# Shared-expert pairs between the last steps of a decoder layer's pair pipeline, and buffers and PSUM banks in another order

## The chip, the core and the metric

The kernel runs on one core of a Trainium2 chip. The metric is the device time of one execution in microseconds, median of several. Work runs on five engines, each with its own instruction queue: TensorE (PE; its weight loads are shown as PEld), VectorE (DVE), ScalarE (ACT), GpSimd (POOL) and SyncE (SP, which here only issues DMAs). They wait for each other through semaphores. The profile shows at each moment which clock TensorE was granted; 1.0 is 2.4 GHz, 0.5 is 1.2 GHz.

## The reference

One decoder layer on 64 sequences of 128 tokens with 256 features: a gated linear scan, a cross attention with a context, and a mixture of 8 experts (2 per token) with a shared expert, each followed by a residual sum and a layer norm.

```python
def _L0_ffn_ref(x, router_w, experts_bias, w1, w3, w2, sw1, sw3, sw2):
    D, H, E, K, S = (256, 512, 8, 2, 1)
    ...
    sg = jnp.einsum('td,sdh->tsh', xf, sw1)
    su = jnp.einsum('td,sdh->tsh', xf, sw3)
    shared_out = jnp.einsum('tsh,shd->td', jax.nn.silu(sg) * su, sw2)
    logits = xf @ router_w.T + experts_bias
    rw, sel = jax.lax.top_k(logits, K)
    rw = jax.nn.softmax(rw.astype(jnp.float32), axis=-1).astype(x.dtype)
    ...
    g = jnp.einsum('td,edh->teh', xf, w1)
    u = jnp.einsum('td,edh->teh', xf, w3)
    eo = jax.nn.silu(g) * u
    moe_out = jnp.einsum('te,teh,ehd->td', cw, eo, w2)
    return (moe_out + shared_out).reshape(b, l, d)
...
x = _layernorm(x + _L0_attn_ref(x, ...), axis=-1)
x = _layernorm(x + _L0_xattn_ref(x, ctx_1024, ...), axis=-1)
x = _layernorm(x + _L0_ffn_ref(x, ...), axis=-1)
```

## The kernel before

Two sequences make a pair, and there are NP = 32 pairs. The program has three stages.

**Pairs' pipeline.** STEPS runs i from -1 to 35. Step i does on each engine the scan of pair i (`a`), the attention of pair i-1 (`b`), the output projection qv and the norm of pair i-2 (`c`), the transposes of pair i-3 (`d` on TensorE) and the router's logits of pair i-4 (`e` on TensorE, `d` elsewhere). Every second step ranks the tokens of two pairs within their experts (`rank_ps`; `place`, `posf` and `posr` on VectorE). The normed rows x2 go to memory twice, as rows (x2d) and transposed (x2Td, x_cols in the trace). GpSimd scatters each pair's rows into the experts' regions with four indirect DMAs, in its step c+4 and after its own part of the norm of a later pair (L484 to L488) and the low half of the row (L528). Products are done in float16 with a high and a low half: values are split by ScalarE (high) and a subtraction (low). The last steps, 32 to 35, have ever less to do, because the pairs run out.

**Hand-over and experts' tiles.** After the last step each engine goes through FILL = 4 pairs of the shared expert. A pair q takes on TensorE three passes of 24 matmuls: `c_g` (gate, into g_ps), `c_u` (up, into u_ps), both at L1166, and `c_down` (L1190). Between them lie ScalarE's tanh `c_tanh` (L659), VectorE's gate product `c_stt1` (L923) and `c_stt2` (L929), ScalarE's high half `c_hi` (L664), the low half (L936, on VectorE) and ScalarE's copy `c_y` of the product into one of FILL + 2 buffers ysh (L669). cthg, ch32, g_ps and u_ps exist once. TensorE's order is up(0), up(1), down(0), up(2), down(1) and so on; all of it stands behind the last rank. Meanwhile VectorE builds the table of tiles (L897 to L918), and SyncE waits for all scatters, writes a block of pad rows behind each expert's rows (L435), loads x_cols of pair 3, and starts the loads of the tiles: rows' places by L450 and four transposing DMAs at L454. 71 tiles of 256 rows then pass through the same three passes (L1166, L1229) and are scattered to expert_out.

**Tail.** The remaining NP - FILL = 28 shared pairs follow, LAST = 28. Tail step t works on pair f = t + FILL: up(f), down(f-1), with the low half on GpSimd (`c_lo`, L550). In the same steps the results are put together: `rows(k)` weighs the two experts' rows and adds x2 (L977, L982), `sums(k)` adds the shared output ysh of pair k (L989) and takes statistics (L773, L777), GpSimd and ScalarE finish the norm, ScalarE stores. `summed(t)` says which pairs step t puts together: one, from t = 1 on, and two in the steps of EXTRA = (6, 12, 18), the double steps.

All buffers of the three stages share one area of on-chip memory: Arena `a` lays out the pipeline's, `f` the shared pairs' from the same start, `r` the tiles' behind it. The eight PSUM banks are given by number. So a shared pair can begin only when the pipeline is done with the buffers and banks below it, and the waits in front of the first pass in TensorE's and SyncE's queues say so (x2T_s, x2_s, posf_s and lg_s on TensorE; hq_mm and addx_s on SyncE).

Of the kernel before, what the change touches and what calls it, by code (L numbers as in the profile page):

```python
# [9 lines left out]
F16 = mybir.dt.float16  # L10
# [25 lines left out]
FILL = 4  # L36
# [36 lines left out]
def build(nc, x, ctxt, xT, cT, Bw, CwT, gwT, gate_b, log_decay, w_sim, w_sim1, b_sim, W_qv, b_qv, rwT, ebias, wunits,  # L73
          c_ident, c_tri, c_iota8, c_iotap, c_jrow, c_ereg, out, xs, ys, x2d, x2Td):
    with ExitStack() as stack:
# [15 lines left out]
        x1T_ps = bank(0)  # L91
        x2T_ps = bank(1).bitcast(F16)
# [90 lines left out]
        c_sb = a.ring(4, W2)  # L183
        xT_sb = a.ring(2, W2)
        cT_sb = a.ring(2, W2)
# [4 lines left out]
        x1pre = a.take(W2)  # L190
        qT = a.take(W2)
# [30 lines left out]
        tge = f.take(NT * E).rearrange("p (j e) -> p j e", e=E)  # L222
        tmask = f.take(E * E).rearrange("p (a b) -> p a b", b=E)
# [4 lines left out]
        tthg = r.take(2 * H)  # L228
        th32 = r.take(2 * H)
# [99 lines left out]
        EXTRA = (6, 12, 18)  # L329
# [15 lines left out]
        def _(sp):  # L345
# [31 lines left out]

            for i in STEPS:
                c, d = i - 2, i - 4
                if SPARE <= i < SPARE + E:  # L380
# [26 lines left out]
            def load_cx(q):  # L407
                wait(sp, cu_mm, q - 2)
                sp.dma_start(cxT[q % 3], x2Td[q]).then_inc(cx_in[q % 3], 16)

# [25 lines left out]
            load_cx(3)  # L436
# [125 lines left out]
        def _(act):  # L562
# [13 lines left out]

            def unit_hi(u):
                act.wait_ge(w_in[u % 4], 16 * (u // 4) + 16)
                s_.activation(wall[:, u, 0, :], stage[u % 4], ACT.Copy, scale=WSCALE).then_inc(whi_s, 1)

            for i in STEPS:
                a, b, c, d = i, i - 1, i - 2, i - 4
                if real(d):
# [3 lines left out]
                    s_.copy(x2T[d % 2], x2T_ps).then_inc(x2T_s, 1)  # L587
                if i >= 1:
# [67 lines left out]
            def c_tanh(q):  # L656
                act.wait_ge(cg_mm, q + 1)
                wait(act, ch32_s, q)
                s_.activation(cthg, g_ps, ACT.Tanh, scale=0.5 / WSCALE).then_inc(cth_s, 1)  # L659

            def c_hi(q):
                act.wait_ge(ch32_s, q + 1)
                wait(act, cyp_mm, q - 1)
                s_.copy(chT[q % 2][:, 0, :], ch32).then_inc(chi_s, 1)  # L664

            def c_y(q):
                act.wait_ge(cyp_mm, q + 1)
# [628 lines left out]
```

## Time and profile before

| | us |
|---|---|
| device time, median of 3 (lowest, highest) | 1406.93 (1406.37, 1410.29) |
| the profiled execution: device time | 1407.08 |
| its span on the core | 1404.8 |
| TensorE busy | 1326.8 (94%) |
| VectorE busy | 884.3 (63%) |
| ScalarE busy | 617.9 (44%) |
| GpSimd busy | 563.7 (40%) |

By TensorE's rows the pairs' pipeline ends with the rank at 535.4 us, the shared pairs in front run from 536.84, the first tile starts at 584.28, the last tile's down pass at 1151.56, and the last pass of the tail at 1392.15. The page first gives the busy time of each engine and then the span in 40 slices of 35 us; rows of single instructions give their start from the span's beginning, their length, and in brackets how long the engine had been idle before and what released it.

### The profile page before, as it was taken

How to read it: one execution, taken by the hardware profiler on the slowest of the kernel's cores; microseconds unless marked ns; L12 is line 12 of the kernel's file. 1: busy time of each engine (PE TensorE's matmuls, PEld its weight loads, DVE VectorE, ACT ScalarE, POOL GpSimd, SP SyncE). 2: the span in 40 equal slices, each digit the busy share in tenths (PEclk: the TensorE clock that was granted, in tenths of full speed). 3: DMA queues.
4: the chain of work that ended last, by engine and by line, in shares of the span. 5: the costliest groups of instructions: out<-in, count | busy, mean ns of one | idle time of the engine just before them, and what ended most of it. 6: DMA issues, size and time to landing. Idle time of an engine off the chain costs nothing.

```text
span 1404.8 us, 32775 instructions
## 1 busy us (share of the span) xinstructions
PE 1326.8 (94%) x10495; PEld 1121.4 (80%) x10496; DVE 884.3 (63%) x2231; ACT 617.9 (44%) x1108; POOL 563.7 (40%) x827
## 2 busy tenths in 40 slices
PE   4999999999999977799999999999999998999995
PEld 2688888888888866588888888888888887888874
DVE  3678888888887655345545445454454547777786
ACT  2566656656666533233333333333333334444443
POOL 1235666666666645022232232222322234444443
PEclk9999999999999988899999999999999999999998
DMA  6345665655544313233222222222222316655542
GB/s 192 112 143 160 199 200 181 193 176 166 187 145 136 106 68 137 69 71 74 64 68 65 65 67 64 65 68 65 67 65 65 85 60 206 190 167 180 182 143 68
DMA packets 201024, 167.98 MB, mean 120 GB/s; under 512 B 113954, under 2 KB 160804, under 8 KB 200932
## 3 DMA queue, kind: packets, MB, share of 16 engines
q1 hardware_dynamic: 178036, 122.80, 31.6%
q0 software_dynamic: 12960, 35.54, 7.3%
q10 hardware_dynamic: 9936, 8.46, 1.8%
q8 instruction: 52, 0.85, 0.3%
q14 instruction: 40, 0.33, 0.1%
HBM read 83.18 MB, written 64.91 MB: 105 GB/s over the span
## 4 chain that ended last, share of the span: by engine, by line
PE 52%; POOL 21%; issue 16%; DVE 6%; ACT 2%; DMA 1%; SPq 1%; ACTq 0%; POOLq 0%; DVEq 0%
PE ps L1166 31%; PE ps L1229 13%; POOL expert_rows L506 8%; POOL nrm L484 3%; POOL area L520 2%; PE ps L1190 2%; POOL area L528 2%; POOL nrm L486 1%; DVE area L929 1%; POOL nrm L488 1%; DVE area L989 1%; POOL nrm L481 1%; PE ps L1057 1%; DVE area L977 1%; PE ps L1069 1%
## 5 line engine op out<-in xcount | busy, mean ns | idle before, releaser
L1166 PE MATMUL ps<-area,wall 128*128 128x256 f16 x4944 | 564.3, 274 | 20.0 <-DMA area<-x_cols 9.0
L1166 PEld LDWEIGHTS ps<-area,wall 128*128 (+1 forms) x4944 | 482.1, 98 | 87.8 <-issue 20.1
L968 DVE SCALAR_TENSOR_TENSOR area<-area,ps 128x1024 f32<-128x1024 f32 x71 | 86.7, 1221 | 196.3 <-ACT area L693 187.9
L1229 PE MATMUL ps<-wall,area 128*128 x1704 | 197.7, 273 | 2.8 <-issue 2.7
L1229 PEld LDWEIGHTS ps<-wall,area 128*128 128x128 f16 x1704 | 165.4, 98 | 26.2 <-issue 7.2
L543 POOL DMA_INDIRECT expert_out<-area,dest x142 | 138.8, 978 | 81.7 <-POOL dest L538 50.0
L685 ACT CAST area<-area 128x1024 f16<-128x1024 f32 x71 | 74.2, 1045 | 207.5 <-DVE area L962 207.5
L538 POOL TENSOR_TENSOR dest<-second,area 128x2 uint32<-128x2 uint32 x71 | 14.0, 198 | 369.8 <-ACT area L689 333.3
L506 POOL DMA_INDIRECT expert_rows<-area,posr x128 | 128.4, 1003 | 32.6 <-issue 32.6
L965 DVE TENSOR_TENSOR area<-area 128x1024 f16<-128x1024 f32 x71 | 87.0, 1226 | 80.1 <-ACT area L685 80.1
L693 ACT ACTIVATE area<-ps 128x1024 f32<-128x1024 f32 x71 | 72.7, 1024 | 140.9 <-PE ps L1166 140.9
L1190 PE MATMUL ps<-wall,area 128*128 128x256 f16 x768 | 90.9, 276 | 11.4 <-POOL area L550 5.4
L550 POOL TENSOR_TENSOR area<-area 128x1024 f16<-128x1024 f32 x27 | 57.5, 2128 | 99.1 <-ACT area L664 99.1
L1190 PEld LDWEIGHTS ps<-wall,area 128*128 128x128 f16 x768 | 75.0, 99 | 24.2 <-POOL area L550 8.5
L962 DVE SCALAR_TENSOR_TENSOR area<-ps,area 128x1024 f32<-128x1024 f32 x71 | 87.0, 1225 | 3.1 <-PE ps L1166 3.0
L1043 PE MATMUL ps<-area 128*128 128x256 f32 x256 | 74.1, 413 | 0.0
L923 DVE SCALAR_TENSOR_TENSOR area<-area,ps 128x1024 f32<-128x1024 f32 x32 | 38.8, 1212 | 54.8 <-ACT area L659 54.6
L484 POOL TENSOR_TENSOR nrm<-nrm,mhalf 128x2 f32<-128x2 f32 x96 | 69.5, 724 | 7.5
L700 ACT ACTIVATE area<-area,nrm 128x256 f32<-128x256 f32 x64 | 34.9, 593 | 78.3 <-POOL nrm L488 78.0
L528 POOL TENSOR_TENSOR area<-area 128x512 f16<-128x512 f32 x32 | 38.4, 1202 | 76.7 <-ACT area L654 76.7
L811 DVE SCALAR_TENSOR_TENSOR wall<-area,wall 128x512 f16<-128x512 f32 x54 | 68.5, 1308 | 0.0
L1045 PE MATMUL ps<-area 128*128 128x256 f32 x256 | 67.5, 387 | 0.0
(155 smaller groups left out, 2019.1 us busy)
## 6 DMA issues: line engine op xcount, KB each, us to landing
area<-expert_out SPq DMA_DIRECT2D x64, 256.0 KB, 3.9
area<-in_wunits SPq DMA_DIRECT2D x54, 256.0 KB, 3.1
area<-in_xT SPq DMA_DIRECT2D x32, 256.0 KB
area<-in_x SPq DMA_DIRECT2D x32, 256.0 KB, 2.9
area<-in_cT SPq DMA_DIRECT2D x32, 256.0 KB, 3.5
area<-in_ctxt SPq DMA_DIRECT2D x32, 256.0 KB, 3.0
x_rows<-area SPq DMA_DIRECT2D x32, 256.0 KB
x_cols<-area SPq DMA_DIRECT2D x32, 256.0 KB, 3.8
```

Of the source, the lines that this page charges most:

```text
L484: g.tensor_tensor(nrm[:, 1, :], nrm[:, 0, :], mhalf[:, :], ALU.pow).then_inc(rs_s, 1)
L506: pool.indirect_dma_start(out=xs[:, :], out_offset=bass.IndirectOffsetOnAxis(ap=posr[:, e // 2 % 2, e % 2 * 4 + n:e % 2 * 4 + n + 1], axis=0),
L543: pool.indirect_dma_start(out=ys[:, :], out_offset=bass.IndirectOffsetOnAxis(ap=dest[:, o.slot(TU), h:h + 1], axis=0), in_=two(tyb[o.slot( ...
L685: s_.copy(thT[b.slot(2)][:, 0, :], th32).then_inc(thi_s, 1)
L693: s_.activation(tthg, g_ps, ACT.Tanh, scale=0.5 / WSCALE).then_inc(tth_s, 1)
L962: v.scalar_tensor_tensor(out=th32, in0=u_ps, scalar=WSCALE ** -2, in1=tthg, op0=ALU.mult, op1=ALU.mult).then_inc(th32_s, 1)
L965: v.tensor_tensor(thT[b.slot(2)][:, 1, :], th32, thT[b.slot(2)][:, 0, :], ALU.subtract).then_inc(tlo_s, 1)
L968: v.scalar_tensor_tensor(out=tthg, in0=tthg, scalar=1.0, in1=g_ps, op0=ALU.add, op1=ALU.mult).then_inc(thg_s, 1)
L1043: mm(o, part(hqT, ch, s), Wqv_sb[:, DC + ch, :], start=False, stop=False)
L1166: last = mm(acc_ps[:, hch * TR:(hch + 1) * TR], wunit(e, w * DC + ch, pw, hch * P, (hch + 1) * P), xT[:, at:at + TR], start=ch == 0 and k ...
L1190: last = mm(two(cy_ps[q % 2])[:, s, :], chT[q % 2][:, pa, at:at + P], wdown(SH, hch, pw), start=hch == 0 and k == 0, stop=hch == HC - 1 an ...
L1229: last = mm(ty_ps[:, h, :], thT[c.slot(2)][:, pa, at:at + P], wdown(ec, hch, pw), start=hch == 0 and k == 0, stop=hch == HC - 1 and k == 2)
```

## The change

FILL becomes 5, so five shared pairs stand in front of the tiles and 27 in the tail. Their passes are no longer all behind the last step, but start in step NP + 1 = 33: on TensorE the gate and up pass of pair 0 stand ahead of step 33, up(1) ahead of step 34, gate of 2 ahead of step 35, down(0) behind the logits of step 34 and up of 2 behind those of step 35; the rest follows behind the last rank. ScalarE, VectorE and SyncE get their parts in the same steps. On GpSimd nothing moves in front of the tiles. VectorE's table is cut by the low half of pair 2 and the gate product of pair 3. EXTRA becomes (5, 10, 15, 20).

So that this is possible, buffers and banks change places. In Arena `a` the context's buffers c_sb and cT_sb move behind those of the scan. x1T_ps and x2T_ps swap banks 0 and 1, u_ps takes banks 4 and 5, ty_ps 6 and 7, and the products of the shared pairs alternate between banks 3 and 0 (pair 0: bank 6). The table's two scratch buffers lie in the tiles' tthg. The blanket waits are replaced by one for each buffer and bank.

```diff
-FILL = 4
+FILL = 5
...
-        x1T_ps = bank(0)
-        x2T_ps = bank(1).bitcast(F16)
+        x1T_ps = bank(1)
+        x2T_ps = bank(0).bitcast(F16)
...
-        g_ps, u_ps = bank(1, 2), bank(3, 2)
-        ty_ps = bank(5, 2).rearrange("p (h n) -> p h n", h=2)[:, :, 0:D]
-        cy_ps = [bank(7), bank(5)]
+        g_ps, u_ps = bank(1, 2), bank(4, 2)
+        ty_ps = bank(6, 2).rearrange("p (h n) -> p h n", h=2)[:, :, 0:D]
+
+        def cy_ps(q):
+
+            return bank(6) if q == 0 else bank((3, 0)[q % 2])
...
-        EXTRA = (6, 12, 18)
+        EXTRA = (5, 10, 15, 20)
...
             for i in STEPS:
                 c, d = i - 2, i - 4
+                if i == NP:
+                    sp.wait_ge(addx_s, NP)
+                    for q in range(3):
+                        load_first(q)
...
-            sp.wait_ge(hq_mm, NP)
-            sp.wait_ge(addx_s, NP)
-            for i in range(2):
-                sp.wait_ge(x2T_out[i], 16 * (FILL // 2))
-            for q in range(3):
-                load_cx(q)
+            for q in range(3, FILL):
+                load_first(q)
             sp.wait_ge(cnti_s, 1)
...
-            load_cx(3)
             sp.wait_ge(table_s, 1)
...
+                if i in (NP + 1, NP + 2):
+                    c_tanh(i - NP - 1)
+                    c_hi(i - NP - 1)
+                if i == NP + 3:
+                    c_y(0)
+                    c_tanh(2)
...
+                if i == NP + 1:
+                    c_stt1(0)
+                    c_stt2(0)
+                if i == NP + 2:
+                    c_lo(0)
+                    c_stt1(1)
+                    c_stt2(1)
+                if i == NP + 3:
+                    c_lo(1)
+                    c_stt1(2)
...
+                if i == NP + 1:
+                    pe.wait_ge(wlo_s, UNITS)
+                    pe.wait_ge(th_s, NP)
+                    c_g(0)
+                    pe.wait_ge(hqT_s, NP)
+                    pe.wait_ge(hc_s, NP)
+                    c_u(0)
+                if i == NP + 2:
+                    c_up(1)
+                if i == NP + 3:
+                    c_g(2)
...
+                if i == NP + 2:
+                    c_down(0)
+                if i == NP + 3:
+                    c_u(2)
...
-            pe.wait_ge(wlo_s, UNITS)
-            pe.wait_ge(x2T_s, NP)
-            pe.wait_ge(x2_s, NP)
-            pe.wait_ge(posf_s, NP // 2)
-            pe.wait_ge(lg_s, NP)
-            for q in range(FILL + 1):
-                if q < FILL:
-                    c_up(q)
-                if q >= 1:
-                    c_down(q - 1)
+            c_down(1)
+            for q in range(3, FILL):
+                c_up(q)
+                if q == 3:
+                    pe.wait_ge(place_s, NP // 2)
+                    pe.wait_ge(count_s, NP // 2)
+                c_down(q - 1)
+            c_down(FILL - 1)
...
-            pe.wait_ge(ysh_s, FILL)
+            pe.wait_ge(x2_s, NP)
+            pe.wait_ge(ysh_s, 1)
...
-            pe.wait_ge(ty_s, NT)
```

The first place is TensorE's queue from the transposes of pair 29 to the first matmuls of qv of pair 31. Before:

```order
L1150 MATMUL ps<-ident_h,area 128x128 x8
L1098 MATMUL ps<-rw_hl,area 128x8 x12
L1038 MATMUL ps<-bias_b,ones_b 128x512
L1043 MATMUL ps<-area 128x256 x2
L1045 MATMUL ps<-area 128x256 x2
```

And now, where L1227 are the transposes, L1171 the logits and L1116 and L1118 qv:

```order
L1227 MATMUL ps<-ident_h,area 128x128 x8
L1068 MATMUL ps<-area,wall 128x256 x48
L1171 MATMUL ps<-rw_hl,area 128x8 x12
L1111 MATMUL ps<-bias_b,ones_b 128x512
L1116 MATMUL ps<-area 128x256 x2
L1118 MATMUL ps<-area 128x256 x2
```

The 48 matmuls with wall, gate and up pass of pair 0, have moved ahead of the logits of pair 29 and of qv of pair 31.

The second place is TensorE's queue from the transposes of pair 30 to the last rank (L1136). Before:

```order
L1150 MATMUL ps<-ident_h,area 128x128 x8
L1098 MATMUL ps<-rw_hl,area 128x8 x12
L1150 MATMUL ps<-ident_h,area 128x128 x8
L1098 MATMUL ps<-rw_hl,area 128x8 x12
L1136 MATMUL ps<-ohb,tri_b 128x32
```

And now, with L1213 the rank and L1092 a down pass:

```order
L1227 MATMUL ps<-ident_h,area 128x128 x8
L1068 MATMUL ps<-area,wall 128x256 x48
L1171 MATMUL ps<-rw_hl,area 128x8 x12
L1092 MATMUL ps<-wall,area 128x256 x24
L1227 MATMUL ps<-ident_h,area 128x128 x8
L1068 MATMUL ps<-area,wall 128x256 x24
L1171 MATMUL ps<-rw_hl,area 128x8 x12
L1068 MATMUL ps<-area,wall 128x256 x24
L1213 MATMUL ps<-ohb,tri_b 128x32
```

Five passes now stand between the transposes of pair 30 and the rank of pairs 30 and 31.

The third place is VectorE's queue from the places of pairs 28 and 29 (posr) to the logits of pair 31. Before:

```order
L866 TENSOR_REDUCE posf<-pm 128x8
L868 CAST posr<-posf 128x8
L820 SCALAR_TENSOR_TENSOR lg<-ps,ebias_sb 128x16
L825 MAX top<-lg 128x8 x2
L829 MAX_INDEX i<-top,lg 128x8 x2
L820 SCALAR_TENSOR_TENSOR lg<-ps,ebias_sb 128x16
```

And now, with L805 the low half, L794 and L800 the gate product:

```order
L903 TENSOR_REDUCE posf<-pm 128x8
L905 CAST posr<-posf 128x8
L805 TENSOR_TENSOR area<-area 128x1024
L794 SCALAR_TENSOR_TENSOR area<-area,ps 128x1024
L800 SCALAR_TENSOR_TENSOR area<-ps,area 128x1024
L857 SCALAR_TENSOR_TENSOR lg<-ps,ebias_sb 128x16
L862 MAX top<-lg 128x8 x2
L866 MAX_INDEX i<-top,lg 128x8 x2
L805 TENSOR_TENSOR area<-area 128x1024
L794 SCALAR_TENSOR_TENSOR area<-area,ps 128x1024
L857 SCALAR_TENSOR_TENSOR lg<-ps,ebias_sb 128x16
```

Three operations of pairs 0 and 1 stand before the logits of pair 30, and two more, of pairs 1 and 2, before those of pair 31.

## Rows read from the trace of the kernel before

**Rows 1.** The page, the span in 40 slices: TensorE's busy tenths and granted clock.
```profile
PE   4999999999999977799999999999999998999995
...
PEclk9999999999999988899999999999999999999998
```

**Rows 2.** Stages of the hand-over: us, busy us per engine (instructions), PEclk, DMA share, GB/s.
```profile
513.00:537.00 24.00, 12.05 (x104) 9.48 (x103) 9.88 (x61) 6.26 (x10) 12.69 (x17) 0.68 0.32 109
537.00:568.00 31.00, 23.61 (x192) 19.82 (x190) 16.27 (x25) 7.40 (x8) 12.49 (x13) 0.83 0.43 147
575.50:576.00 0.50, 0.50 (x7) 0.46 (x5) 0.28 (x1) 0.00 (x0) 0.00 (x0) 1.00 0.00 0
```

**Rows 3.** TensorE in order of time, hand-over: start us, length us, work [idle before, releaser].
```profile
513.09 0.62 PE L1150 MATMUL ps<-ident_h,area 128*128 128x128 f16 x8
517.01 0.48 PE L1098 MATMUL ps<-rw_hl,area 128*128 128x8 f16 x12 [3.29 <-ACT area L587]
...
517.96 2.07 PE L1043 MATMUL ps<-area 128*128 128x256 f32 x4
...
522.54 1.03 PE L1043 MATMUL ps<-area 128*128 128x256 f32 x4
...
536.84 13.29 PE L1166 MATMUL ps<-area,wall 128*128 128x256 f16 x96 [1.10 <-DMA area<-x_cols]
...
552.59 5.40 PE L1166 MATMUL ps<-area,wall 128*128 128x256 f16 x48
...
568.47 7.62 PE L1166 MATMUL ps<-area,wall 128*128 128x256 f16 x48 [7.86 <-DMA area<-x_cols]
...
584.28 10.98 PE L1166 MATMUL ps<-area,wall 128*128 128x256 f16 x96 [1.74 <-issue]
```

**Rows 4.** GpSimd in order of time, hand-over.
```profile
531.11 1.04 POOL L506 DMA_INDIRECT expert_rows<-area,posr  x1 [0.17 <-issue]
...
547.55 1.78 POOL L506 DMA_INDIRECT expert_rows<-area,posr  x1 [0.30 <-issue]
...
552.18 0.97 POOL L506 DMA_INDIRECT expert_rows<-area,posr  x1 [0.30 <-issue]
```

**Rows 5.** VectorE in order of time, hand-over.
```profile
525.34 0.76 DVE L773 BATCH_NORM_STATS2 bn<-ps 128x6 f32<-128x256 f32 x2 [6.00 <-PE ps L1047]
...
536.51 0.17 DVE L868 CAST posr<-posf 128x8 uint32<-128x8 f32 x1
...
547.27 1.23 DVE L936 TENSOR_TENSOR area<-area 128x1024 f16<-128x1024 f32 x1 [1.11 <-ACT area L664]
```

**Rows 6.** SyncE's queue in order of time, hand-over: issues.
```profile
500.31 0.37 SPq L404 DMA_DIRECT2D x_rows<-area  x1
...
564.89 0.47 SPq L409 DMA_DIRECT2D area<-x_cols  x1
568.67 0.41 SPq L450 DMA_DIRECT2D area<-expert_rows  x1
...
575.04 0.42 SPq L450 DMA_DIRECT2D area<-expert_rows  x1
```

**Rows 7.** TensorE in order of time, tail.
```profile
1208.79 5.40 PE L1166 MATMUL ps<-area,wall 128*128 128x256 f16 x48
...
1218.34 5.42 PE L1166 MATMUL ps<-area,wall 128*128 128x256 f16 x48 [1.53 <-DVE area L923]
...
1226.88 5.40 PE L1166 MATMUL ps<-area,wall 128*128 128x256 f16 x48
...
1317.41 5.42 PE L1166 MATMUL ps<-area,wall 128*128 128x256 f16 x48 [1.53 <-DVE area L923]
...
1326.13 5.42 PE L1166 MATMUL ps<-area,wall 128*128 128x256 f16 x48
...
1378.46 5.42 PE L1166 MATMUL ps<-area,wall 128*128 128x256 f16 x48
```

**Rows 8.** VectorE in order of time, tail.
```profile
1321.66 2.15 DVE L989 TENSOR_TENSOR area<-area 128x512 f32<-128x512 f32 x1 [1.68 <-ACT area L669]
```

More of the change, by code:

```diff
@@ L190, in build @@
         x1pre = a.take(W2)
+        c_sb = a.ring(4, W2)
+        cT_sb = a.ring(2, W2)
         qT = a.take(W2)
@@ L778, in stats, with c_stt1, c_stt2, c_lo @@
                 last.then_inc(mv_s, 1)
+            def c_stt1(q):
+                dve.wait_ge(cth_s, q + 1)
+                v.scalar_tensor_tensor(out=cthg, in0=cthg, scalar=1.0, in1=g_ps, op0=ALU.add, op1=ALU.mult).then_inc(cthg_s, 1)
+            def c_stt2(q):
+                dve.wait_ge(cu_mm, q + 1)
+                dve.wait_ge(cthg_s, q + 1)
+                wait(dve, clo_s, q)
+                v.scalar_tensor_tensor(out=ch32, in0=u_ps, scalar=WSCALE ** -2, in1=cthg, op0=ALU.mult, op1=ALU.mult) \
+                    .then_inc(ch32_s, 1)
+            def c_lo(q):
+                dve.wait_ge(chi_s, q + 1)
+                v.tensor_tensor(chT[q % 2][:, 1, :], ch32, chT[q % 2][:, 0, :], ALU.subtract).then_inc(clo_s, 1)
             for i in STEPS:
@@ L1032, in part, with up, c_g, c_u @@
                 return buf[:, (ch * 2 + s) * P:(ch * 2 + s + 1) * P]
+            def up(acc_ps, e, w, xT):
+                for hch in range(HC):
+                    for ch in range(DC):
+                        for k, (pa, pw) in enumerate(SAME_W):
+                            at = (pa * DC + ch) * TR
+                            last = mm(acc_ps[:, hch * TR:(hch + 1) * TR], wunit(e, w * DC + ch, pw, hch * P, (hch + 1) * P),
+                                      xT[:, at:at + TR], start=ch == 0 and k == 0, stop=ch == DC - 1 and k == 2)
+                return last
+            def c_g(q):
+                pe.wait_ge(cx_in[q % 3], 16 * turn(q, 3) + 16)
+                wait(pe, cthg_s, q)
+                up(g_ps, SH, 0, cxT[q % 3]).then_inc(cg_mm, 1)
+            def c_u(q):
+                wait(pe, ch32_s, q)
+                up(u_ps, SH, 1, cxT[q % 3]).then_inc(cu_mm, 1)
+            def c_up(q):
+                c_g(q)
+                c_u(q)
+            def c_down(q):
+                pe.wait_ge(clo_s, q + 1)
+                wait(pe, ysh_s, q - 1)
+                for s in range(2):
+                    for hch in range(HC):
+                        for k, (pa, pw) in enumerate(PARTS):
+                            at = hch * TR + s * P
+                            last = mm(two(cy_ps(q))[:, s, :], chT[q % 2][:, pa, at:at + P], wdown(SH, hch, pw),
+                                      start=hch == 0 and k == 0, stop=hch == HC - 1 and k == 2)
+                last.then_inc(cyp_mm, 1)
             for i in STEPS:
                 a, b, c, d, e = i, i - 1, i - 2, i - 3, i - 4
+                if i == NP + 1:
[9 more added lines that the diff above has]
+                    c_g(2)
                 def bias(dst, which):
```

102 lines of the change are left out of this document (35 added, 67 removed).

## The prediction, made before the changed kernel was timed

> **What bounds the kernel now.** I read the page first, then the span by stages, then each engine in order of time where TensorE is not full. The slices show TensorE at 9 tenths or more nearly everywhere; the exceptions are the start, the last slice, and slices 15 to 17 (492 to 597 us), where the granted clock falls too [rows 1]. That hole is the hand-over from the pairs' pipeline to the experts' tiles. From 513 to 537 us TensorE works 12.05 of 24 us at a mean clock of 0.68, from 537 to 568 it works 23.6 of 31 [rows 2]. The reader is to see two things in TensorE's rows [rows 3]. It waits 3.29 us for a copy before the logits at 517.01 and comes back at half clock. And the four shared pairs run at the far end, from 536.84 on, the fourth after a wait of 7.86 us for its x_cols, so that the first tile starts at 584.28.
>
> What does the first tile really need? Its rows are gathered only after every scatter. GpSimd starts the scatter of pair 28 at 531.11 and the last of the sixteen left at 552.18 [rows 4]. SyncE then writes eight pad blocks, loads x_cols of pair 3 (564.89) and starts tile 0 at 568.67 [rows 6]. No DMA moves any more in 575.5 to 576.0 [rows 2]; I put tile 0's landing at 575.5 (estimate: the issue plus four transposes). TensorE takes it at 584.28. So 8.8 us lie between data and use, and they are there because TensorE is late with shared pairs 2 and 3. From 513 on two chains run side by side: (a) TensorE's own work, (b) qv of pair 31, norm, low part, scatters, pads, tile 0. Before, (a) ends last.
>
> Behind the tiles, the tail of 28 shared pairs is bound by TensorE too: 48 and 24 matmuls a pair back to back, 7.86 us, with small losses around the double steps and 8.72 us a pair behind the last of them [rows 7].
>
> **Part 1: one pair less in the tail.** Matmuls are only moved. 24 cost 2.62 us at full clock (48 in 5.24, read off the start of the next group; the row shows 5.40 with the drain [rows 3]), a pair 7.86. Five pairs instead of four in front take 7.86 from the tail. The four double steps cost more than three: a double step delays a pair to 9.55 us (1208.79 to 1218.34) and the next to 8.54 (to 1226.88), so +1.69 +0.68 = +2.37 [rows 7]. Against that, the slow steps. After the third double step every pair takes 8.72, seven intervals from 1317.41 to 1378.46 [rows 7], because the sums have caught up with the shared output: the add stands waiting for ScalarE's copy of the very last product, then runs beside GpSimd's low part and takes 2.15 us [rows 8]. With FILL = 5 the sums catch up after the fourth double step, at t = 21, and only four such intervals are left: -3 x 0.86 = -2.6. Sum for the tail: -7.86 + 2.37 - 2.6 = **-8.1 us**. The tail is at the end of the path, so this counts in full. The drain behind pair 31 is unchanged (sums 30 and 31 are left over in both).
>
> **Part 2: passes in the hole.** Three passages set chain (b).
>
> First, gate and up pass of pair 0 stand before the logits of pair 29 and qv of pair 31. They start when the transposes at 513.09 end, 513.7; their x_cols were issued after the store at 500.31, when SyncE had nothing else [rows 6]. They end at 513.7 + 5.2 = 518.9, where before the logits began at 517.01. But before, qv ran half of its matmuls at half clock (2.07 us for four, 1.03 at full [rows 3]): about 1.9 us lost after a wait of 3.29 us. Without that wait I expect full clock: 518.9 + 0.4 logits + 0.3 bias + 5.4 qv = 525.1. Before, the statistics started at 525.34 [rows 5]. The five microseconds fit where waiting and half clock were. Cost on chain (b): 0.
>
> Second, the rank of pairs 30 and 31 comes late. In front of it stand now five more passes: gate and up of 1, down of 0, gate and up of 2. From 525.9 on: 5.2 + 0.4 + 2.6 + 0.6 (transposes of 31) + 2.6 + 0.4 gives 537.7, up of 2 to 540.3; VectorE has two gate products ahead of the logits of 31 (1.2 us each, as the low part in [rows 5], which is as long), ready at about 541.3, so places at about 542.8 in place of 536.7 (the cast at 536.51 [rows 5]). GpSimd asks for them only behind eight scatters of pairs 28 and 29: at 1.27 us each (0.97 and 0.30 idle [rows 4]) that was 542.5 before. Cost 0.3 us, or nothing if the scatters themselves are later.
>
> Third, the low parts. VectorE's low part of pair 0 (1.23 us) falls at about 527.2, on GpSimd's four small operations of the norm of pair 31; that of pair 1 at about 535.4, on a scatter. What such a meeting costs the trace shows once: the low part at 547.27 [rows 5] and the scatter at 547.55, 1.78 us where the others take 0.97 [rows 4]. Two new ones at 0.8, and the third takes the place of the old one: **+1.6 us** on chain (b), and it swallows the 0.3 above. The Trainium skill (GPSIMD Engine Reference, Specifications) names it: the SBUF interfaces are shared with VectorE, with contention against VectorE instructions that have two SBUF inputs. It speaks against laying shared work beside the scatters, and this trace agrees; without the rule the first tile would come 1.6 us sooner, and the time would be 1392.5.
>
> x_cols of pair 3 leaves SyncE's queue between pads and tile 0 (0.47 us of issue). I take nothing for it: the wait for the pads hides it.
>
> So tile 0 lands at 575.5 + 1.6 = 577.1. TensorE has then ended: down 1 to 544.5, up 3, down 2 and up 4 to 557.5, down 3 to 560.1, down 4 behind its low part at about 565. It waits some 12 us and restarts cold. After the wait of 7.86 us 48 matmuls took 7.62 instead of 5.40 [rows 3]: +2.2, up to 2.8 by the 96 at 536.84 (13.29, against 10.5 at full); I take 2.4. Tile 1 is issued 6.4 us behind tile 0 (568.67, 575.04 [rows 6]), and the slow gate pass of tile 0 and its up pass last 7.7, so it does not hold TensorE. Sum in front: 577.1 + 2.4 - 584.28 = **-4.8 us**. Between, 71 tiles keep their pace; the start of the program is untouched, since banks and buffers only change addresses.
>
> **Sum.** -8.1 - 4.8 = -12.9. The profiled execution took 1407.08 (span 1404.8), 0.15 over the median of 1406.93; 1406.93 - 12.9 = 1394.0.
>
> **Rivals.** (B) The clock does not hold in the hole, because the short waits between passes are enough to drop it. For it: the clock was at half after each gap. Against it: no gap that I work out before 541 is longer than 0.5 us, and 552 to 560 ran at full. Price with the first two passes and qv at half: 5.2 + 1.9, so 7 us on chain (b): 1401. (C) The same on the whole stretch, the case slower than before. At half, the two passes and qv end at 535.5; the five passes ahead of the rank last 26 and it comes at 566; the last eight scatters start at 567, not 542.5, and tile 0 lands 24.5 us late, at 600. That is +15.8 in front, -8.1 behind: 1415. It decides from a delay of chain (b) of about 17 us on, and the slack for the rank is only about 1 us, so each microsecond on TensorE before 541 counts once it is spent. (D) The hole gives nothing: passes wait for a load or a bank, or tile 0 lands as late as TensorE was. Then the tail alone stays: 1399. (E) The sums catch up one double step earlier, the tail has five more intervals of 8.72 instead of 7.86, +4.3: 1398. Against it: at t = 16 to 20 the sum asks for a product that is a step old, as before at t = 13 to 18. (F) The meetings of VectorE and GpSimd cost nothing: 1392.5.
>
> **Chances.** Forecast with F 0.74 (1390 to 1397), B 0.09, D 0.07, E 0.06, C 0.03, other 0.01. The range takes the forecast with its unknowns (landing of tile 0 +-1, meetings 0 to 3, cold start 2.2 to 2.8, full clock in the hole) and D and E, up to 1400. A measurement of this kernel can tell about 0.3%, 4.2 us: D and E lie beyond that, on the faster side, B too, but so near the bound that I give a third of it to no change. So faster 0.93, same 0.04, slower 0.03.
>
> **What the profile after would show.** TensorE: 48 matmuls at about 513.7, granted clock 1.00 from 513 to 540, statistics of pair 31 at 525 to 526. GpSimd: scatter of pair 28 at 532, no wait before that of pair 30, the last at about 553.8. A wait of 10 to 13 us before the first tile, which starts at 577 at half clock. Tail: one pair less, four delays of about 1.5 us, 8.72 us only after the fourth. I am wrong if the clock in 513 to 540 is below 1, if the rank stands behind the scatters' need, or if the last stretch is not shorter by 8.

## The result, and the profile after

The changed kernel takes **1389.16 us** (median of 4 runs, 1388.04 to 1389.58) against 1407.20 us before (4 runs): a ratio of 0.9872, 95% interval 0.986 to 0.9885, so 1.3% faster. The forecast was 1394.0, with a range from 1390 up to 1400; the result is 4.8 us under the forecast and below the range. The profiled execution took 1389.58 (span 1387.3), 17.5 us less than the one of before.

The page of the kernel after, TensorE's busy tenths and granted clock in 40 slices:
```profile
PE   4999999999999999699999999999999999999996
...
PEclk8899999999999999899999999999999999999998
```
The hole of slices 15 to 17 [rows 1] has shrunk to one slice. By stages (us, then busy us and instructions of PE, PEld, DVE, ACT, POOL, then granted clock, DMA share, GB/s):
```profile
512.00:524.00 12.00, 12.00 (x104) 10.42 (x103) 7.05 (x28) 4.66 (x7) 6.33 (x8) 1.00 0.25 88
524.00:540.00 16.00, 14.92 (x166) 13.04 (x163) 9.79 (x33) 6.96 (x9) 9.82 (x12) 1.00 0.39 126
540.00:563.00 23.00, 21.02 (x197) 18.52 (x198) 16.32 (x32) 6.56 (x8) 9.61 (x10) 1.00 0.39 135
563.00:573.60 10.60, 0.50 (x5) 0.20 (x2) 1.06 (x4) 0.80 (x2) 0.00 (x0) 0.71 0.28 72
573.60:576.00 2.40, 2.37 (x12) 1.69 (x13) 0.44 (x2) 0.00 (x0) 0.19 (x1) 0.50 0.22 35
```
TensorE is nearly full (26.9 of 28 us from 512 to 540) and at full clock where it was half idle at 0.68 [rows 2], and then has nothing at all for 10 us. TensorE in order of time (start us, length us, work, [idle before, releaser]); L1068 is a gate or up pass, L1092 a shared down pass, L1272 a tile's down pass, L1213 the last rank, L1156 the similarity pass ahead of pair 31's qv:
```profile
499.53 2.05 PE L1156 MATMUL ps<-area 128*128 128x128 f32 x8 [1.65 <-ACT area L667]
...
512.54 5.40 PE L1068 MATMUL ps<-area,wall 128*128 128x256 f16 x48
...
524.41 5.40 PE L1068 MATMUL ps<-area,wall 128*128 128x256 f16 x48
...
539.98 0.19 PE L1213 MATMUL ps<-ohb,tri_b 128*128 128x32 bf16 x1 [0.95 <-DVE ohb L883]
...
560.70 2.79 PE L1092 MATMUL ps<-wall,area 128*128 128x256 f16 x24 [1.98 <-DVE area L805]
573.63 12.91 PE L1068 MATMUL ps<-area,wall 128*128 128x256 f16 x96 [10.13 <-DMA area<-expert_rows]
586.38 2.78 PE L1272 MATMUL ps<-wall,area 128*128 x24
...
1158.87 5.42 PE L1068 MATMUL ps<-area,wall 128*128 128x256 f16 x48 [1.78 <-DVE area L794]
...
1325.54 5.42 PE L1068 MATMUL ps<-area,wall 128*128 128x256 f16 x48 [1.52 <-DVE area L794]
...
1334.26 5.42 PE L1068 MATMUL ps<-area,wall 128*128 128x256 f16 x48
...
1360.43 5.42 PE L1068 MATMUL ps<-area,wall 128*128 128x256 f16 x48
```
These answer to [rows 3] and [rows 7]. The first shared passes stand at 512.54 and 524.41, the last down pass at 560.70; then TensorE waits for tile 0. Chain (b), from qv of pair 31 over its norm, the scatters and the pads to tile 0, ends last now. GpSimd, for [rows 4]:
```profile
526.17 0.84 POOL L491 TENSOR_TENSOR nrm<-mv,nrm 128x2 f32<-128x2 f32 x1
...
530.39 1.04 POOL L511 DMA_INDIRECT expert_rows<-area,posr  x1 [0.17 <-issue]
...
535.35 1.22 POOL L511 DMA_INDIRECT expert_rows<-area,posr  x1 [0.30 <-issue]
...
544.52 0.97 POOL L511 DMA_INDIRECT expert_rows<-area,posr  x1 [0.30 <-issue]
...
549.72 1.36 POOL L511 DMA_INDIRECT expert_rows<-area,posr  x1 [0.30 <-issue]
551.38 0.97 POOL L511 DMA_INDIRECT expert_rows<-area,posr  x1 [0.30 <-issue]
```
VectorE, for [rows 5]: the statistics of pair 31, the low half of pair 0, the places of pairs 30 and 31, the low half of pair 2 and an operation of the table.
```profile
523.96 0.76 DVE L785 BATCH_NORM_STATS2 bn<-ps 128x6 f32<-128x256 f32 x2 [3.00 <-PE ps L1120]
...
525.73 1.23 DVE L805 TENSOR_TENSOR area<-area 128x1024 f16<-128x1024 f32 x1
...
541.11 0.17 DVE L905 CAST posr<-posf 128x8 uint32<-128x8 f32 x1
...
544.53 1.24 DVE L805 TENSOR_TENSOR area<-area 128x1024 f16<-128x1024 f32 x1
...
549.50 0.73 DVE L951 TENSOR_TENSOR area<-area,skip 128x568 f32<-128x568 f32 x1
```
SyncE's issues, for [rows 6]: the eight pad blocks, then tile 0.
```profile
555.10 8.38 SPq L441 DMA_DIRECT2D expert_rows<-padrow  x8
566.73 0.41 SPq L455 DMA_DIRECT2D area<-expert_rows  x1
```

**Where the 17.5 us went**, from points that both traces have. Tile 0's down pass starts at 586.38; before at 595.10 (not among the rows ahead; the 96 matmuls of 584.28 [rows 3] stand before it): -8.72. The tiles, to the tail's first up pass (1157.29 before, 1149.07 after): +0.50. That interval to the next up pass, 11.50 before, is 9.80 (1149.07 to 1158.87): -1.70. The tail from there to pair 31's up pass, 209.67 before (to 1378.46), is 201.56: -8.11. The drain behind it: +0.53. Sum -17.5.

### The profile page after: what moved, and what is told of

It is laid out like the page before. It is cut to its first block, busy times and chain, and to the rows that moved or that the text cites. A ratio compares the mean times of both kernels' runs of the same rounds, so it can differ in the third digit from the quotient of the medians.

```text
span 1387.3 us, 32777 instructions
## 1 busy us (share of the span) xinstructions
PE 1320.8 (95%) x10495; PEld 1119.8 (81%) x10496; DVE 883.0 (64%) x2232; ACT 616.8 (44%) x1108; POOL 562.9 (41%) x826
## 4 chain that ended last, share of the span: by engine, by line
PE 52%; POOL 21%; issue 17%; DVE 5%; ACT 2%; DMA 1%; SPq 1%; ACTq 0%; POOLq 0%; DVEq 0%
PE ps L1068 31%; PE ps L1272 14%; POOL expert_rows L511 8%; POOL nrm L489 3%; POOL area L525 3%; PE ps L1092 2%; POOL area L533 2%; POOL nrm L491 1%; POOL nrm L493 1%; DVE area L800 1%; POOL nrm L486 1%; PE ps L1130 1%; POOL area L555 1%; DVE area L1007 1%; PE ps L1142 1%
## 5 line engine op out<-in xcount | busy, mean ns | idle before, releaser
L1068 PE MATMUL ps<-area,wall 128*128 128x256 f16 x4944 | 561.7, 273 | 19.1 <-DMA area<-expert_rows 10.1
L1068 PEld LDWEIGHTS ps<-area,wall 128*128 (+1 forms) x4944 | 481.2, 98 | 84.2 <-issue 26.5
L1272 PE MATMUL ps<-wall,area 128*128 x1704 | 197.8, 273 | 3.4 <-issue 3.4
L1272 PEld LDWEIGHTS ps<-wall,area 128*128 128x128 f16 x1704 | 165.4, 98 | 26.8 <-issue 7.8
L1092 PE MATMUL ps<-wall,area 128*128 128x256 f16 x768 | 91.7, 277 | 11.4 <-DVE area L805 7.0
L1092 PEld LDWEIGHTS ps<-wall,area 128*128 128x128 f16 x768 | 75.3, 99 | 23.9 <-DVE area L805 7.5
L1116 PE MATMUL ps<-area 128*128 128x256 f32 x256 | 73.2, 409 | 0.0
L794 DVE SCALAR_TENSOR_TENSOR area<-area,ps 128x1024 f32<-128x1024 f32 x32 | 38.9, 1215 | 48.3 <-ACT area L585 48.3
L1118 PE MATMUL ps<-area 128*128 128x256 f32 x256 | 66.4, 382 | 0.0
```

The source lines that it names most:

```text
L1068: last = mm(acc_ps[:, hch * TR:(hch + 1) * TR], wunit(e, w * DC + ch, pw, hch * P, (hch + 1) * P), xT[:, at:at + TR], start=ch == 0 and k ...
L1092: last = mm(two(cy_ps(q))[:, s, :], chT[q % 2][:, pa, at:at + P], wdown(SH, hch, pw), start=hch == 0 and k == 0, stop=hch == HC - 1 and k ...
L1116: mm(o, part(hqT, ch, s), Wqv_sb[:, DC + ch, :], start=False, stop=False)
L1272: last = mm(ty_ps[:, h, :], thT[c.slot(2)][:, pa, at:at + P], wdown(ec, hch, pw), start=hch == 0 and k == 0, stop=hch == HC - 1 and k == 2)
```

## Experiments

T1 in each expectation is the theory as it stood then. Ratios are to the kernel before, with 95% intervals; each is the median of three rounds and the profiled run.

### The load alone: e1

To the kernel before, x_cols of pair 3 loaded ahead of the wait for the counts:
```diff
+            load_cx(3)
             sp.wait_ge(cnti_s, 1)
...
-            load_cx(3)
```


> The kernel before, with one line moved: SyncE loads x_cols of shared pair 3 ahead of its wait for the scatters and of the pad blocks, not behind them. Theory 1 (before, TensorE was late only because pair 3 waited for this load; the scatters' chain had tile 0 ready 9 us before use): the wait of 7.86 us goes, pair 3 ends at about 571, tile 0 starts on its data at about 575 after a wait, cold: 1407 - 9.3 + 1.9 = 1399.5. Theory 2 (the gain of the change comes from laying the passes into the waits ahead of 536, the load's place is incidental): TensorE's work from 536.84 on is unchanged, at most 1 us, 1406.

1401.25 us, 0.9961 (0.9947 to 0.9975). TensorE:
```profile
558.91 5.40 PE L1166 MATMUL ps<-area,wall 128*128 128x256 f16 x48
...
574.39 12.71 PE L1166 MATMUL ps<-area,wall 128*128 128x256 f16 x96 [3.63 <-DMA area<-expert_rows]
```
The wait of 7.86 us is gone, tile 0 starts 9.9 us sooner, but behind a new wait of 3.63 us and at half clock: the median falls by 6 us. With chain (a) shortened, chain (b) shows at once. Tile 0's down pass comes 8.2 us sooner (586.93 for 595.10), of which 2.2 are lost again behind it, in the tiles (0.6), the tail (1.0) and the drain (0.6); that is why the time is 1.75 us over the 1399.5 that T1 gave. A third of what the change brings needs no pass moved.

### Five pairs behind the pipeline, and four in it: e2, e9

e2 is the kernel before with FILL = 5, EXTRA = (5, 10, 15, 20) and the loads of pairs 3 and 4 ahead of the counts: one pair from the tail to the hand-over, none of it between the pipeline's steps. Room for it comes from two small tables laid over a buffer that is free by then.
```diff
-FILL = 4
+FILL = 5
...
-        EXTRA = (6, 12, 18)
+        EXTRA = (5, 10, 15, 20)
...
+            load_cx(3)
+            sp.wait_ge(x2T_out[0], 48)
+            load_cx(4)
```


> The kernel before with FILL = 5, EXTRA = (5, 10, 15, 20) and the loads of pairs 3 and 4 ahead of the wait for the scatters, but with all five pairs behind the last rank, as before. Theory 1 (chain of TensorE and chain of the scatters race): TensorE ends pair 4 at 536.8 + 2.7 + 5 x 7.86 + 2 = 580.8, later than tile 0's data (575), so the first tile starts at about 581, warm: -3.5 in front, -8.1 in the tail, 1395.5. Theory 2 (how the passes are laid does not matter once the loads are early): as the changed kernel, 1389.

1394.69 us, 0.9912 (0.9895 to 0.9928).
```profile
581.29 10.91 PE L1168 MATMUL ps<-area,wall 128*128 128x256 f16 x96 [1.74 <-issue]
```
Tile 0 is taken at 581.29, at full clock; its rows were issued at 568.75, so TensorE is the late one, as before. Laying the passes in the hole is worth 1394.69 - 1389.16 = 5.5 us on top.

e9 is the kernel after with the sizes of before: laid between the steps, but four pairs.
```diff
-FILL = 5
+FILL = 4
...
-        EXTRA = (5, 10, 15, 20)
+        EXTRA = (6, 12, 18)
```


> The changed kernel with FILL = 4 and EXTRA = (6, 12, 18) again: the passes of four pairs laid into the hand-over, buffers, banks and early loads as in the change, the tail of the kernel before. Theory 1 (the chain over qv, scatters and pads sets the first tile, whatever TensorE has to do): the first tile starts at about 573.5 and cold as in the changed kernel, so the whole front part of the gain stays, -8.8, and the tail part goes: 1398. Rival (with a pair less TensorE takes the first tile sooner): below 1396.

1399.12 us, 0.9942 (0.9926 to 0.9959). TensorE:
```profile
572.10 12.93 PE L1068 MATMUL ps<-area,wall 128*128 128x256 f16 x96 [12.81 <-DMA area<-expert_rows]
...
1147.36 5.40 PE L1068 MATMUL ps<-area,wall 128*128 128x256 f16 x48 [0.33 <-DVE area L794]
...
1159.54 7.07 PE L1068 MATMUL ps<-area,wall 128*128 128x256 f16 x48 [4.17 <-DVE area L794]
```
Laying them out moves tile 0 about as far as in the kernel after (572.10 and 573.63), the wait is only longer. The 10 us to the kernel after (1399.12 to 1389.16) are the fifth pair: the tail's first interval is 12.18 here and 9.80 after, and from there to pair 31's up pass it is 210.64 us instead of 201.56, with seven intervals of 8.72 behind the last double step; tile 0 is 1.5 us earlier against that.

### What a delay costs at either place: e3, e4

e3 makes the gate pass of pair 0 twice, ahead of qv of pair 31; e4 adds the same pass behind the rank, ahead of pair 3. The pass writes what is written again, and is not used.
```diff
+                    pe.wait_ge(cx_in[0], 16)
+                    up(g_ps, SH, 0, cxT[0])
```


> The changed kernel with the gate pass of pair 0 done twice (24 matmuls more, the first result is overwritten), in front of the logits of pair 29 and qv of pair 31. Theory 1 (from there on the chain over qv, scatters and pads sets the first tile): +2.6 us, 1391.8, though TensorE has 10 us of idle before the first tile. Theory 2 (TensorE's idle there shows it has time to spare): 0, 1389.2.

> The changed kernel with a gate pass of 24 matmuls more behind the last rank and down(1), into the same bank that the gate pass of pair 3 then overwrites. Theory 1 (behind the last rank TensorE is off the path): 0 us, 1389.2, TensorE's wait before the first tile 2.6 us shorter. Rival (TensorE's own work still sets the first tile): +2.6, 1391.8.

e3: 1393.15 us, 0.99 (0.9884 to 0.9917). e4: 1389.74 us, 0.9878 (0.9862 to 0.9895).
```profile
576.78 12.82 PE L1068 MATMUL ps<-area,wall 128*128 128x256 f16 x96 [9.29 <-DMA area<-expert_rows]
```
```profile
572.81 13.18 PE L1068 MATMUL ps<-area,wall 128*128 128x256 f16 x96 [5.29 <-DMA area<-expert_rows]
```
Ahead of qv, 2.62 us of matmuls move the statistics of pair 31 by 2.6 (from the similarity pass before them it is 27.02 us, 24.43 in the kernel after), tile 0 by 3.15 (573.63 to 576.78) and the median by 4.0. What is over 2.6 isn't the pass: the wait behind the last pad was 0.7 longer in this execution (3.97 for 3.25), and the tail's first interval 0.8 (10.62 for 9.80). Behind the rank it takes 4.84 us out of TensorE's wait (10.13 to 5.29: TensorE ends 4.0 later, 1.67 of it a last down pass that ran mostly at half clock, and tile 0 lands 0.8 sooner) and the time stays. So two chains do race, and in the kernel after (b) ends last by about 10 us.

### The meetings on GpSimd: e5

```diff
-                    c_lo(0)
...
+                if c == NP - 1:
+                    c_lo(0)
```
This puts VectorE's low half of pair 0 ahead of the statistics of pair 31, off GpSimd's norm.

> The changed kernel with VectorE's low half of pair 0 directly ahead of the statistics of pair 31, where VectorE waits 3 us for qv, not behind the places of pairs 28 and 29. Theory 1 (beside it GpSimd's multiply of the norm of pair 31 took 0.84 us where it takes 0.19, and that lies on the chain to the first tile): that multiply takes 0.2 us, and everything behind it, the first tile too, comes 0.65 us sooner: 1388.5. Rival (the meeting costs nothing on the path): 1389.2 and the scatter of pair 28 stays 6.4 us behind the start of the statistics.

1389.61 us, 0.9868 (0.9852 to 0.9885): no change that the medians can tell. The trace does:
```profile
525.78 0.20 POOL L491 TENSOR_TENSOR nrm<-mv,nrm 128x2 f32<-128x2 f32 x1
...
534.32 1.29 POOL L511 DMA_INDIRECT expert_rows<-area,posr  x1 [0.30 <-issue]
```
The norm's multiply takes 0.20 us instead of 0.84, so the meeting there is real and costs 0.64. The sixteen scatters take 21.30 us from first to last instead of 20.99: three of them last 1.29 to 1.36. What is saved in one place is half given back in the other.

### The clock of the first tile: e6

76 matmuls whose results nobody reads, between the last shared down pass and tile 0:
```diff
+            for k in range(76):
+                mm(u_ps[:, 0:TR], wunit(SH, DC, 0, 0, P), cxT[0][:, 0:TR], start=True, stop=True)
```


> The changed kernel with 76 matmuls of 128x256 in TensorE's wait before the first tile, into the up bank that tile 0 overwrites; their result is not used. They last 8.3 of the 10.1 us of the wait. Theory 1 (after the wait the first passes of the tiles run at half clock and lose 1.9 us): the granted clock stays at 1.00, the first 96 matmuls take 10.9 us instead of 12.9, 1387.3. Rival (tile 0's and 1's rows set the pace there, the clock costs nothing): 1389.2, with a wait for rows behind the first pass.

1388.61 us, 0.9868 (0.9852 to 0.9885).
```profile
561.73 8.46 PE L1253 MATMUL ps<-area,wall 128*128 128x256 f16 x76
573.42 12.32 PE L1068 MATMUL ps<-area,wall 128*128 128x256 f16 x96 [3.23 <-DMA area<-expert_rows]
```
A miss as a test: the row stopped 3.23 us short of tile 0 and the clock fell again (0.50 from 573.4 to 575.4). The 96 matmuls and what follows took 12.15 instead of 12.75. How little that leaves to gain shows in e11.

### The tail's double steps and a sixth pair: e7, e8, e10

```diff
-        EXTRA = (5, 10, 15, 20)
+        EXTRA = (5, 10, 15, 23)
```


> The changed kernel with EXTRA = (5, 10, 15, 23) in place of (5, 10, 15, 20). Theory 1 (behind the last double step the sums wait for the newest product and every pair takes 8.72 us instead of 7.86): one such interval is left instead of four, -2.6 us, 1386.6. Rival (the last pairs are slow for another reason, such as the loads running dry): the last four intervals stay at 8.72, 1389.2.

1387.82 us, 0.9862 (0.9846 to 0.9879), span 1384.1 instead of 1387.3.
```profile
1348.59 5.42 PE L1068 MATMUL ps<-area,wall 128*128 128x256 f16 x48 [1.52 <-DVE area L794]
...
1357.32 5.42 PE L1068 MATMUL ps<-area,wall 128*128 128x256 f16 x48
```
One interval of 8.73 is left of four: the slow intervals follow the last double step wherever it stands, as the prediction's working assumed. In the span -3.2 us, in the medians -1.3, where T1 had -2.6; the two sets of runs overlap (1386.41 to 1388.84 and 1388.04 to 1389.58), so the trace shows this and the medians only lean that way.

e8 lays six pairs, with one output buffer fewer to make room:
```diff
-FILL = 5
+FILL = 6
...
-        ysh = ysh + r.ring(2, W2)
+        ysh = ysh + r.ring(1, W2)
...
-        EXTRA = (5, 10, 15, 20)
+        EXTRA = (4, 8, 12, 16, 20)
```


> The changed kernel with FILL = 6, EXTRA = (4, 8, 12, 16, 20), and one buffer less behind the front ones (7 in all, as now). Theory 1 (TensorE has 10 us of idle before the first tile): the sixth pair fits in, TensorE ends it at about 570.5, tile 0 starts at the same 573.6, cold or half cold; the tail is shorter by 7.86, longer by a double step of 2.4, and has three slow intervals instead of four: -6.4 to -8.3, 1381 to 1383. Rival 1 (buffers or ScalarE and VectorE set the pace of the shared pairs there): pair 5 ends after 574 and each microsecond over counts. Rival 2 (with 7 buffers in all, ScalarE's copy waits for the sums in the tail): the tail's intervals get longer than 7.86.

1383.19 us, 0.9827 (0.9811 to 0.9844). Tile 0 is taken at 573.53, as after, with a wait of 3.54 us before it: the sixth pair lay in the idle time and cost nothing there. e10 is e8 with EXTRA = (4, 9, 13, 18, 23) and the low half moved as in e5.

> FILL = 6 as in e8_six, with EXTRA = (4, 9, 13, 18, 23) and the low half of pair 0 ahead of the statistics of pair 31. Theory 1: against e8_six no interval of 8.72 us is left behind the last double step (three there: -2.6) and the norm of pair 31 is 0.65 shorter, which the scatters' collisions may take back as in e5_low_early: 1380.2. Rival (doubles this late push sums into the drain behind the last pass): the stretch behind the last up pass gets longer than 26.7 us, and 1382 or more.

1379.97 us, 0.9808 (0.979 to 0.9826), and no slow interval left.
```profile
575.00 5.55 PE L1069 MATMUL ps<-area,wall 128*128 128x256 f16 x48 [3.60 <-DMA area<-expert_rows]
581.37 5.66 PE L1069 MATMUL ps<-area,wall 128*128 128x256 f16 x48 [0.82 <-DMA area<-expert_rows]
```
Here the clock held over a wait of 3.60 us (1.00 from 571.4 to 580.5), where it fell over 3.23 in e6 and 3.54 in e8. And a warm TensorE finds tile 1 not there yet.

### Chain (b) itself: e11, e12

The pads need the counts, which are ready at 541 us, but SyncE waited for all scatters before it wrote them. Pads and scatters go to different rows, so in the kernel after the wait is moved behind the pads:
```diff
-            for i in range(4):
-                sp.wait_ge(row_out[i], 64 * (NP // 4))
...
+            for i in range(4):
+                sp.wait_ge(row_out[i], 64 * (NP // 4))
```


> The changed kernel with the wait for the scatters behind the eight pad blocks instead of ahead of them (the two write different rows). Theory 1 (chain to the first tile: last scatter landed, pads, tile 0): the pads run beside the scatters from 541 on, tile 0 is issued at about 554.5 instead of 566.7 and has landed at 561.5; now TensorE's own work (end of down(4) at 563.3) sets the first tile, at about 564.4 and at full clock: -9.2 -1.9 = -11.1, 1378. Rival 1 (pads and scatters share the DMA engines, and GpSimd's scatters are delayed by what is saved): 1384 or more. Rival 2 (TensorE's work set the first tile in the changed kernel already): 1389.

1379.99 us, 0.9812 (0.9793 to 0.9831). SyncE, then TensorE:
```profile
541.22 9.60 SPq L439 DMA_DIRECT2D expert_rows<-padrow  x8
557.15 0.41 SPq L455 DMA_DIRECT2D area<-expert_rows  x1
...
563.50 0.42 SPq L455 DMA_DIRECT2D area<-expert_rows  x1
```
```profile
564.00 5.70 PE L1068 MATMUL ps<-area,wall 128*128 128x256 f16 x48 [1.65 <-DMA area<-expert_rows]
571.06 5.53 PE L1068 MATMUL ps<-area,wall 128*128 128x256 f16 x48 [1.36 <-DMA area<-expert_rows]
576.43 2.78 PE L1272 MATMUL ps<-wall,area 128*128 x24
```
From the last scatter's start to tile 0's issue it is 6.91 us (550.24 to 557.15) where it was 15.35 (551.38 to 566.73). Eight pads and one completion are off the chain: 9.2 us in the medians for two lines moved, more than a sixth pair brought (6.0, e8). It isn't all there was. The chain that ended last, at the last scatter, in this kernel and then in the kernel after (start us, us, what):
```profile
550.24 5.59 DMA expert_rows<-area,posr
```
```profile
551.38 2.63 DMA expert_rows<-area,posr
...
563.10 2.50 DMA expert_rows<-padrow
```
The last scatter lands in 5.59 us with the pads beside it (5.32 in e12) and in 2.63 without: 3 us of the gain are given back there.

e12 puts e7's double step into it, EXTRA = (5, 10, 15, 23).

> Edit: the kernel with the pads written ahead of the wait for the rows, and in it the last double step moved from turn 20 to turn 23 of the tail's 24 double passes. Both gains stand by themselves: the pads' move gave 1389.16 to 1379.99 by the medians (spans 1387.3 to 1377.1), the late double step 1389.16 to 1387.82 (spans 1387.3 to 1384.1). T1, that they lie in stretches that don't touch (ahead of tile 0, and behind the tail's twentieth turn): intervals of 8.73 us behind the last double step fall from four to one, the span comes down by about 3 us to 1374.1, and the time lies between 1376.9 (as the spans) and 1378.7 (as the medians): 1378. T2, that the tail's shorter chain is given back at the drain, where VectorE's sums then end last: the last pass to the end of the span grows by what the intervals lose, and the time stays at 1380.

**1377.72 us**, 0.9792 (0.9774 to 0.981): the best version, 11.4 us under the changed kernel, and as T1 had it. Against e11 that is 2.3 us in the medians, and the two sets of runs overlap. The span is 1376.3, not 1374.1: from tile 0's first pass to the tail's last up pass it is 3.05 us shorter than in e11 (565.72 to 1349.51, 564.00 to 1350.84), but tile 0 was taken 1.7 us later and the drain was 0.5 us longer in this execution. TensorE ran the last shared down pass in front of tile 0 mostly at half clock there (4.30 us from 561.58, 2.79 in e11), and took tile 0 without a wait, so that here chain (a) was level with (b).

## Where the prediction was right, and where it was wrong

**The bound: right.** TensorE was late with shared pairs, the passes laid there fitted into the hole, and the second chain then set tile 0. e1, e3 and e4 show each half: a shorter (a) brings out (b), a delay on (b) counts in full, one on (a) not at all.

**Part 1, the tail: right, to 0.1 us.** -8.1 forecast, -8.11 measured. The delays around a double step, the 7.86 between and the 8.72 behind the last one (1325.54 to 1334.26; four to 1360.43) stand where they were put. Rival E is out, and e7 shows that the place of the last double step sets their count.

**What part 1 left out, the largest miss.** I took the tail's first interval for untouched, without a reason. It was 11.50 and is 9.80, because VectorE's product comes 1.78 us late instead of 3.48: -1.7. VectorE comes to the product behind `rows` and `sums`, which wait for the load of expert_out, and SyncE issues that load only when the last tile's scatter has landed. The chain that ended last has that scatter, before and then after:
```profile
1156.52 4.16 DMA expert_out<-area,dest
```
```profile
1148.30 2.41 DMA expert_out<-area,dest
```
In both it starts 0.77 us ahead of the tail's first up pass. From its start to the issue of the load it was 4.17 to 4.42 us in the three kernels with four pairs (before, e1, e9), and 2.43 or 2.44 in all eleven with five or six. So the 1.7 us are the landing of one scatter. Why it lands later with four pairs stays open. The first interval itself was 9.7 to 10.7 with five or six pairs and 11.5 to 12.2 with four. Against the 1.7 stand +0.5 over the 71 tiles and +0.5 in the drain.

**Part 2, first passage: right.** A pass ahead of qv at no cost: the statistics came at 523.96, forecast 525.1, with the clock at 1.00 from 512 to 540. Rivals B and C are out. The 1.1 to 1.4 us by which they are early aren't the change's. Both kernels fall to half clock in the similarity pass of this step or behind it; before it came back behind 508, after at 506.3 or so; after, the fall was earlier too, and the pass itself took 2.05 us for 1.13. Two rows of before:
```profile
499.46 1.13 PE L1083 MATMUL ps<-area 128*128 128x128 f32 x8 [1.64 <-ACT area L641]
...
506.42 1.90 PE L1047 MATMUL ps<-area 128*128 128x256 f32 x4
```
From that similarity pass to the statistics it was 25.88 us before and 24.43 after, but 24.27 in e1, where nothing is laid, and 25.54 in e10, where everything is. All traces fall into two groups: where the pass took 2.04 or 2.05 us it was 24.27 to 24.43 (after, e1, e4, e6 to e9, e11; e3 with its 2.62 more 27.02), and where it took 1.13 it was 25.51 to 25.91 (before, e2, e5, e10, e12). Within a group, laid and not laid differ by 0.4 us or less; the phase is worth 1.1 to 1.6 us. It goes with the execution and not with the edit: before and e1 have the same code up to there, and so have e11 and e12, which show 24.38 and 25.51.

**Second passage: right.** The places were ready at 541.28, forecast 542.8, and the scatter that needs them started at 541.98 without a wait.

**Third passage: the step whose price failed.** "Two new ones at 0.8 ... +1.6 us". The norm's multiply paid 0.65 (0.84 for 0.19; e5 takes it back to 0.20). The scatters paid nothing net: 20.99 us from first to last against 21.07, since the three that are met now last 1.22, 1.08 and 1.36, 0.75 more than 0.97 each, and the old one of 1.78, 0.81 more, was gone. One of the low halves, at 544.53, falls on a scatter and leaves it at 0.97. So +0.57 instead of +1.6.

A price for each meeting was the wrong kind of price. What GpSimd's instruction lost was what was left of VectorE's when it began, less 0.11 to 0.14 us:

| GpSimd's instruction | VectorE's | left of it then | GpSimd's took longer by |
|---|---|---|---|
| scatter at 547.55, before | low half from 547.27 | 0.95 | 0.81 |
| multiply at 526.17, after | low half from 525.73 | 0.79 | 0.65 |
| scatter at 549.72, after | table, L951, from 549.50 | 0.51 | 0.39 |
| scatter at 535.35, after | low half from 534.50 | 0.38 | 0.25 |
| scatter at 548.34, after | table, L947, from 547.83 | 0.23 | 0.11 |
| scatter at 544.52, after | low half from 544.53 | begins behind it | 0.00 |

The meetings of the experiments fit it too (e2: 1.03 left, 0.90 longer; e1: 0.76 and 0.63; e5: 0.46 and 0.32), and it could be read off the trace before (the norm's multiply at 318.18 began with 0.34 left of an addition, L873, and took 0.40 for 0.19). Where GpSimd's instruction began first or in the same moment it lost nothing: two operations of the table stood beside scatters before as well (538.65 and 540.36), at no cost. Nor did the gate products cost anything, which read one of their two inputs from PSUM (before, the scatter at 543.74 began with 0.69 us of one left and took 0.96). Operations of 0.3 us that began within 0.1 us ahead of a scatter cost nothing either (before, 534.77 and 534.80), though 0.26 was left of them; the rule doesn't cover these. So the 0.8 of the trace before was a meeting with nearly the whole low half left; what had to be estimated was the moment, not the count. The Trainium skill (GPSIMD Engine Reference, Specifications) names VectorE instructions with two SBUF inputs, and the traces agree; it gives no price. Rival F, no cost at all, is as wrong by 0.57 as I was by 1.0.

**The landings.** SyncE's two waits, for the last scatter and for the last pad, were each 0.57 us shorter: from the last scatter's start to the first pad 4.29 before (552.18 to 556.47) and 3.72 after, from the last pad's end to tile 0's issue 3.82 and 3.25. I had held both. They aren't of one kind. The first was 4.21 to 4.29 in the three kernels with all passes behind the rank (before, e1, e2) and 3.52 to 3.72 in the nine that lay them out and write the pads behind the scatters, so it goes with the change; what in it shortens the landing no run shows. The second was 3.05 to 4.85 over all of these, 3.97 in e3 and 4.85 in e6 with the passes laid, so one trace on each side can't give it to the change. Nor is it the x_cols load that left the queue: without it in that place e3 has 3.97 and e1 4.29. Tile 0's landing was right: 6.90 us from issue to first pass, estimated 6.83.

**The cold start: 1.9 instead of 2.4,** 12.75 from tile 0's first pass to its down pass, where TensorE at full clock had 10.82. The upper bound of 2.8 in the forecast set 13.29, a length with the drain, against 10.5 without it; beside the row of 10.98 it is 2.3. e11 shows that this isn't the price of the clock alone. With the clock at 1.00 it took 12.43, 1.36 of it a wait for tile 1, issued 6.35 us behind tile 0. A warm start would have saved 0.3 to 0.9 us here (e10: 11.87), which is all that e6 could find.

**In sum.** The span fell by 17.5 us where 12.9 were forecast. Four terms of the sum were mis-sized, all in one direction: the tail's first interval, put at nothing, was -1.7; the landings, held, were -1.1; the meetings were +0.6 for +1.6; the cold start was 1.9 for 2.4. Another 1.4 is the phase, less 0.1 for tile 0's landing. In front that makes -8.7 for -4.8, and behind it 0.7 more, the first interval less tiles and drain. The mechanism stands, and the sizes failed. The phase and the second landing, 2.0 of the 4.6, are of the kind by which executions differ, so how far the result fell from the forecast is in part chance. The range allowed for +-1 on the landing, nothing for the first interval and nothing for the phase.

## What to carry to other kernels

Where two chains race, write down the second one's own length before the first is cut: here it capped the gain, and its cheapest cut (writes that depend on nothing waited for, moved ahead of the wait) was worth more than another pair of work laid into the hole. A stage read from one execution on each side has a phase in it; put a microsecond or so of it into the range, whichever way the edit goes. Price a meeting of two engines by what is left of the one that began first, not by the case that the trace happens to show. And count what stands behind a cold start before buying the clock back: the next transfer can hold the same place.

## What the runs showed of the hardware

- The clock's fall isn't settled by the length of the wait alone. The granted clock fell in or right behind waits of 3.23 us (e6), 3.54 (e8) and 3.63 (e1), and held at 1.00 over 3.60 (e10). In front of the last shared down pass TensorE waited 1.95 or 1.98 us in eight kernels: in e3, e4 and e12 the pass then ran mostly at half clock (4.30 to 4.46 us; granted clock 0.64 over the 4.2 us in e12), in after, e5, e6, e7 and e11 at full (2.79 or 2.80).
- A GpSimd instruction that begins while VectorE runs a two-input operation of 0.7 to 1.2 us, none of it from PSUM, loses what is left of that, less 0.11 to 0.14 us (losses of 0.11 to 0.90 us seen). One that begins first, or beside a gate product with one input in PSUM, loses nothing.
- The last scatter landed later in the kernels that write pads into the same DRAM tensor beside it: 2.63 us without (after), 5.59 and 5.32 with them (e11, e12).
- From start to landing the last scatter took 2.63 us in the kernel after, 0.97 of it on GpSimd, and the last pad 2.50, of which some 0.4 is its issue. The Trainium skill (DMA: Bandwidth & Descriptors, Anatomy of one DMA, on DMAs that GpSimd issues) says that the confirmation of the write is most of a DMA's fixed cost. No run here splits the time, but e11 shows what follows for a kernel: one such wait can be shared by whatever is issued before it.
